# A 32-unit image pipeline written out without its loop, with a rotated stage order and other edge loads

## What was changed

`run_steps` writes every step straight, with constant semaphore targets. `STEP` begins at another place and has a partly different order, and fewer stages are issued a step early. `window_ready` becomes one semaphore for each half of the rows. For every unit but the first, SyncE waits for the edge products of the unit before, issues the loads of the next x, and then the window moves.

```diff
-    (FRONT, "gray"), (DEPTH, "aug0"), (MIX, "add4"), (MIX, "k"), (DEPTH, "top0"), (SCAN, "gnorm0"), (DEPTH, "v"), (SCAN, "gnorm1"), (FRONT, "norm"),
...
-    (SCAN, "level7"), (DEPTH, "score1"), (SCAN, "av0"), (DEPTH, "peak3"), (SCAN, "av1"),
+    (DEPTH, "slot"), (DEPTH, "scatter"), (MIX, "low"), (DEPTH, "pick"), (SCAN, "level5"), (MIX, "mus0"), (DEPTH, "select"), (SCAN, "level6"),
+    (MIX, "mus1"), (DEPTH, "gate"), (SCAN, "keep"), (DEPTH, "q"), (FRONT, "edge0"), (MIX, "add0"), (DEPTH, "k"), (MIX, "add1"), (DEPTH, "peak0"),
+    (SCAN, "level7"), (FRONT, "edge1"), (DEPTH, "peak1"), (DEPTH, "score0"), (SCAN, "av0"), (DEPTH, "peak2"), (DEPTH, "score1"), (SCAN, "av1"),
+    (FRONT, "gray"), (SCAN, "gnorm0"), (DEPTH, "v"), (MIX, "r"), (DEPTH, "peak3"), (MIX, "add4"), (SCAN, "gnorm1"), (MIX, "mus4"), (DEPTH, "top0"),
+    (MIX, "w1"), (DEPTH, "aug0"), (SCAN, "o_turn"), (MIX, "k"), (DEPTH, "cross0"), (DEPTH, "top1"), (FRONT, "norm"), (DEPTH, "aug1"), (SCAN, "out"),
...
+    (SCAN, "logit"), (DEPTH, "sum1"), (SCAN, "level3"), (FRONT, "turn"), (DEPTH, "o_turn"), (DEPTH, "key"), (DEPTH, "y"), (DEPTH, "rank"),
+    (SCAN, "near3"), (MIX, "shift"), (SCAN, "near"), (SCAN, "near4"), (SCAN, "level4"),
@@ run_steps
-    for s in range(first, min(start, last)):
-        step(None, 0, s)
-    if turns:
-        with eng.Fori(0, turns) as i:
-            step(i, 2, start)
-            step(i, 2, start + 1)
-    for s in range(start + 2 * turns if turns else min(start, last), last):
-        step(None, 0, s)
+    for s in range(min(map(lag, STEP)), units + max(map(lag, STEP))):
+        for stage in STEP:
+            u = Unit(None, 0, s - lag(stage))
+            if 0 <= u.first < units and stage in stages:
+                stages[stage](u)
@@ build
-        window_ready = event("window_ready", IMG * len(WINDOW_MOVES), 16)
+        window_ready = [event(f"window_ready{r}", IMG * len(WINDOW_MOVES) // 2, 16) for r in range(T // P)]
@@ SyncE, gray_stage
                 sp.wait_ge(*gray_ready.done(u))
+                nxt = back(u, -1)
+                if not opens(u):
+                    wait_banks(sp, Slots.filled, *[(front, back(u, 1), F_EDGE(r, 1)) for r in range(T // P)])
+                    if u.i is not None or nxt.first < units:
+                        load(nxt)
                 for img in range(1 if opens(u) else IMG):
                     fill_window(sp, img)
-                nxt = back(u, -1)
-                if u.i is not None or nxt.first < units:
+                if opens(u):
                     load(nxt)
@@ ScalarE, gray_stage
-                    wait_banks(act, Slots.filled, *[(front, back(u, 1), F_EDGE(r, 1)) for r in range(2)])
+                    for moved in window_ready:
+                        act.wait_ge(*moved.done(back(u, 1)))
@@ TensorE, edge
-                    pe.wait_ge(*window_ready.done(u))
+                    pe.wait_ge(*window_ready[r].done(u))
```

More of the change, by code:

```diff
@@ L206 @@
 STEP = [
-    (FRONT, "gray"), (DEPTH, "aug0"), (MIX, "add4"), (MIX, "k"), (DEPTH, "top0"), (SCAN, "gnorm0"), (DEPTH, "v"), (SCAN, "gnorm1"), (FRONT, "norm"),
-    (MIX, "r"), (SCAN, "o_turn"), (DEPTH, "exp0"), (DEPTH, "exp1"), (DEPTH, "cross0"), (DEPTH, "top1"), (MIX, "w1"), (MIX, "mus4"), (SCAN, "spread"),
-    (DEPTH, "value0"), (DEPTH, "aug1"), (DEPTH, "sum0"), (SCAN, "out"), (MIX, "w2"), (DEPTH, "cross1"), (SCAN, "diag"), (SCAN, "norm"),
-    (DEPTH, "exp2"), (SCAN, "totals"), (SCAN, "level0"), (DEPTH, "exp3"), (SCAN, "near0"), (MIX, "g0"), (DEPTH, "value1"), (SCAN, "level1"),
@@ L211 @@
[L211 to L214, removed]
@@ L215 @@
-    (DEPTH, "k"), (DEPTH, "peak0"), (DEPTH, "peak1"), (DEPTH, "peak2"), (DEPTH, "q"), (FRONT, "edge0"), (FRONT, "edge1"), (DEPTH, "score0"),
-    (SCAN, "level7"), (DEPTH, "score1"), (SCAN, "av0"), (DEPTH, "peak3"), (SCAN, "av1"),
+    (DEPTH, "slot"), (DEPTH, "scatter"), (MIX, "low"), (DEPTH, "pick"), (SCAN, "level5"), (MIX, "mus0"), (DEPTH, "select"), (SCAN, "level6"),
+    (MIX, "mus1"), (DEPTH, "gate"), (SCAN, "keep"), (DEPTH, "q"), (FRONT, "edge0"), (MIX, "add0"), (DEPTH, "k"), (MIX, "add1"), (DEPTH, "peak0"),
@@ new lines @@
+    (SCAN, "level7"), (FRONT, "edge1"), (DEPTH, "peak1"), (DEPTH, "score0"), (SCAN, "av0"), (DEPTH, "peak2"), (DEPTH, "score1"), (SCAN, "av1"),
+    (FRONT, "gray"), (SCAN, "gnorm0"), (DEPTH, "v"), (MIX, "r"), (DEPTH, "peak3"), (MIX, "add4"), (SCAN, "gnorm1"), (MIX, "mus4"), (DEPTH, "top0"),
+    (MIX, "w1"), (DEPTH, "aug0"), (SCAN, "o_turn"), (MIX, "k"), (DEPTH, "cross0"), (DEPTH, "top1"), (FRONT, "norm"), (DEPTH, "aug1"), (SCAN, "out"),
+    (DEPTH, "exp0"), (SCAN, "spread"), (DEPTH, "exp1"), (DEPTH, "value0"), (MIX, "w2"), (SCAN, "diag"), (SCAN, "norm"), (DEPTH, "sum0"),
@@ new lines @@
+    (SCAN, "level0"), (SCAN, "near0"), (MIX, "g0"), (DEPTH, "exp2"), (DEPTH, "cross1"), (SCAN, "level1"), (SCAN, "norm2"), (SCAN, "near1"),
+    (MIX, "g1"), (DEPTH, "exp3"), (SCAN, "totals"), (FRONT, "norm2"), (DEPTH, "value1"), (SCAN, "near2"), (SCAN, "level2"), (MIX, "v"),
+    (SCAN, "logit"), (DEPTH, "sum1"), (SCAN, "level3"), (FRONT, "turn"), (DEPTH, "o_turn"), (DEPTH, "key"), (DEPTH, "y"), (DEPTH, "rank"),
+    (SCAN, "near3"), (MIX, "shift"), (SCAN, "near"), (SCAN, "near4"), (SCAN, "level4"),
@@ L238 @@
 SHIFT = {
[L239 to L245, removed]
+    (FRONT, "gray"): -1, (MIX, "shift"): -1, (SCAN, "diag"): -1, (SCAN, "level0"): -1, (SCAN, "level1"): -1, (SCAN, "level2"): -1,
+    (SCAN, "level3"): -1, (SCAN, "level4"): -1, (SCAN, "near"): -1, (SCAN, "near0"): -1, (SCAN, "near1"): -1, (SCAN, "near2"): -1,
+    (SCAN, "near3"): -1, (SCAN, "near4"): -1, (SCAN, "spread"): -1, (SCAN, "totals"): -1, (DEPTH, "key"): -1, (DEPTH, "rank"): -1,
+    (DEPTH, "scatter"): 1,
 }
@@ L259, in run_steps @@
 def run_steps(eng, units, stages):
[L261 to L265, removed]
+    for s in range(min(map(lag, STEP)), units + max(map(lag, STEP))):
         for stage in STEP:
-            u = Unit(i, per, first - lag(stage))
-            inside = i is not None or 0 <= u.first < units
-            if inside and stage in stages:
+            u = Unit(None, 0, s - lag(stage))
+            if 0 <= u.first < units and stage in stages:
                 stages[stage](u)
-    for s in range(first, min(start, last)):
-        step(None, 0, s)
-    if turns:
-        with eng.Fori(0, turns) as i:
-            step(i, 2, start)
-            step(i, 2, start + 1)
-    for s in range(start + 2 * turns if turns else min(start, last), last):
-        step(None, 0, s)
 def build(nc, a, units):
@@ L440, in fill_window @@
                 taps_of = bass.AP(tensor=first.tensor, offset=first.offset, ap=[[list(gray[:].ap[0])[0], n], [1, 3], [1, D]])
-                eng.dma_start(window[3 * at:3 * (at + n), b, img], taps_of).then_inc(window_ready.sem, 16)
+                eng.dma_start(window[3 * at:3 * (at + n), b, img], taps_of).then_inc(window_ready[b * BLK // P].sem, 16)
         block = ctx.enter_context(nc.Block())
```

## The computation

```python
h = tok(x)      # gray = sum of 3 weighted colours; two 3x3 Scharr convolutions; (|a| + |b|) / 2
h = h + attn(layernorm(h))   # token shift, 5 mixes, r w k v g, rwkv6 scan, group norm, silu(g), @ W_o
h = h + ffn(layernorm(h))    # top_k of 128 of 256 tokens by gate, q k v, softmax, @ W_o, scatter back
```

## Baseline

| | before |
|---|---|
| median of 3 runs (lowest to highest) | 2217.58 us (2210.35 to 2223.85) |
| profiled execution: its own time, its span | 2215.32 us, 2213.3 us |
| PE (TensorE) busy | 1952.9 us, 88% |
| DVE (VectorE) busy | 1607.7 us, 73% |
| ACT (ScalarE) busy | 1254.8 us, 57% |
| POOL (GpSimd) busy | 1062.4 us, 48% |
| chain that ended last | PE 70%, issue 9%, DVE 8%, ACT 5%, POOL 5% |
| mean granted TensorE clock | 0.966 |

### Profiler output for the unedited kernel

How to read it: one execution, slowest core, us unless ns; L and a number is a source line. 1 busy time by engine, 2 the same in 40 slices (tenths; PEclk the granted TensorE clock), 3 DMA queues, 4 the chain that set the end, 5 groups by cost and what they waited for, 6 DMA issues and landing times.

```text
span 2213.3 us, 81145 instructions
## 1 busy us (share of the span) xinstructions
PE 1952.9 (88%) x32640; PEld 1293.4 (58%) x32640; DVE 1607.7 (73%) x3077; ACT 1254.8 (57%) x2305; POOL 1062.4 (48%) x1073
## 2 busy tenths in 40 slices
PE   1579998998999999898998999899898989999976
PEld 0246665665656666565666656566565656666655
DVE  0387887787768777777887868778676887787742
ACT  1356665665656556555665656566565655565541
POOL 2465455445545444544554545544554555455400
PEclk9799999999999999999999999999999999999987
DMA  4221112222111222211122211222211122210000
GB/s 143 76 77 49 62 61 67 70 70 61 39 59 54 71 70 70 61 32 59 62 70 71 61 40 51 62 70 70 62 45 55 55 69 70 70 33 12 12 12 20
DMA packets 129046, 128.61 MB, mean 58 GB/s; under 512 B 9196, under 2 KB 127660, under 8 KB 128684
## 3 DMA queue, kind: packets, MB, share of 16 engines
q1 hardware_dynamic: 126152, 120.76, 17.6%
q10 hardware_dynamic: 2532, 2.58, 0.4%
HBM read 53.45 MB, written 16.78 MB: 32 GB/s over the span
## 4 chain that ended last, share of the span: by engine, by line
PE 70%; issue 9%; DVE 8%; ACT 5%; POOL 5%; DMA 1%; SPq 1%; ACTq 1%; DVEq 0%; POOLq 0%
PE ring_psum L1105 9%; PE ring_psum L1228 6%; PE ring_psum L1085 5%; PE ring_psum L1263 5%; PE ring_psum L1156 5%; PE ring_psum L1129 4%; PE ring_psum L1302 3%; PE ring_psum L1093 3%; PE ring_psum L1211 3%; PE ring_psum L1181 3%; PE ring_psum L1254 3%; PE ring_psum L1344 3%; PE ring_psum L1271 3%; PE ring_psum L1289 2%; PE ring_psum L1323 2%
## 5 line engine op out<-in xcount | busy, mean ns | idle before, releaser
L539 POOL TENSOR_TENSOR mixed<-mixed,xT 128x512 f32<-128x512 f32 x320 | 404.9, 1299 | 597.8 <-DVE mixed L886 597.8
L919 DVE TENSOR_TENSOR r_heads<-r_heads,totals 128x1024 f32<-128x1024 f32 x192 | 271.3, 1413 | 0.0
L886 DVE SCALAR_TENSOR_TENSOR mixed<-ring_psum,vecs,delta 128x512 f32<-128x512 f32 x320 | 219.2, 743 | 49.8 <-PE ring_psum L1129 49.5
L1010 DVE TENSOR_REDUCE peak<-ring_psum 128x4 f32<-128x512 f32 x256 | 161.6, 684 | 118.5 <-PE ring_psum L1302 118.5
L917 DVE TENSOR_TENSOR rk<-rk,totals 128x256 f32<-128x256 f32 x192 | 127.4, 664 | 79.5 <-PE ring_psum L1197 55.6
L1085 PE MATMUL ring_psum<-window,band 102*32 102x512 f32 x1024 | 121.4, 616 | 49.9 <-DMA window<-gray 49.9
L607 ACT ACTIVATE xn<-h,rstd 128x256 f32<-128x256 f32 x256 | 132.5, 589 | 44.4 <-POOL rstd L499 44.4
L1289 PEld LDWEIGHTS ring_psum<-vA,AT 128*32 128x32 f32 x8192 | 88.7, 110 | 96.3 <-issue 92.5
L1197 PE MATMUL ring_psum<-r_heads,rk 128*32 128x64 f32 x5632 | 128.9, 228 | 15.4 <-DVE r_heads L919 14.4
L591 ACT ACTIVATE AT<-ring_psum 128x512 f32<-128x512 f32 x256 | 132.2, 603 | 14.4 <-PE ring_psum L1323 13.9
L570 POOL TENSOR_TENSOR o_var<-o_var,eps 128x8 f32<-128x8 f32 x64 | 13.0, 203 | 248.8 <-DVE o_var L947 248.8
(11 more groups left out here) (141 smaller groups left out, 4711.2 us busy)
## 6 DMA issues: line engine op xcount, KB each, us to landing
x_in<-in_x SPq DMA_DIRECT2D x192, 256.0 KB, 4.5
window<-gray SPq DMA_DIRECT2D x252, 102.0 KB
window<-gray SPq DMA_DIRECT2D x252, 99.0 KB
out_h<-h SPq DMA_DIRECT2D x64, 256.0 KB, 2.1
window<-gray SPq DMA_DIRECT2D x126, 3.0 KB
window<-gray ACTq DMA_DIRECT2D x4, 102.0 KB
window<-gray ACTq DMA_DIRECT2D x4, 99.0 KB
w_g<-in_w_g SPq DMA_DIRECT2D x1, 256.0 KB
```

The lines of the kernel that those rows point to most:

```text
L539: g.tensor_tensor(m, m, sel(u, xT)[:, f, :, 1:T + 1], ALU.add).then_inc(mixed_ready.sem, 1)
L886: w.scalar_tensor_tensor(mixed[i % (NMIX - 1)][:, f], mix.bank(u, k)[:], x_bias(i, f), delta[:, f], ALU.add, ALU.mult).then_inc(mix.drain( ...
L919: w.tensor_tensor(r_right, r_right, view(t, at, [[0, NH], [2, blocks], [0, H]]), ALU.mult).then_inc(decayed.sem, 1)
L1010: w.tensor_reduce(view(peak, img * FC * P + 2 * DH * g, [[P, FC], [DH, 2]]), scores, AX.X, ALU.max).then_inc(depth.drain(u, D_SCORE(n)), 1)
```

## Forecast, written ahead of the run

TensorE, 88% busy, was taken to bound the kernel. From 2217.6 us, 70 came off for the seams and 5 for the new order, and 3 went back for the other engines: about 2145 us, range 2112 to 2175 us.

## On the chip

Change in run time: -5.6%.

The changed kernel takes 2093.5 us (median of 4, 2087.7 to 2096.7) against 2216.8 us for the kernel before: ratio 0.944, 95% interval 0.9405 to 0.9476, 123 us faster. The profiled execution spans 2092.3 us. The forecast was 2145 us with a range of 2112 to 2175 us, so the direction held and the size did not.

What follows compares the result with a forecast made beforehand.

Steps and rivals of the forecast that it cites:

- TensorE bounds the steady stretch: Whole span: TensorE is 88% busy and no other engine passes 73%, so its standing or slow time counts.
- The seam costs 4.1 us of waiting and 1.7 us of slow w_k products, 70 us over the loop: Between loop turns, at w_k: 50 to 54 us of waiting and about 20 us of slow matmuls go, 70 to 74 us.
- The new order gains 5 us: TensorE's short waits for o_att and key, 45.2 us in all: some go, others come, 5 us gained.
- the emptying: Pipeline's fill and drain: about the same depth from gray to scatter is kept; no term in the sum.
- Three us back since the other engines lose time to catch up: Without seams the other engines have less time to catch up with TensorE, so 3 us is put back.
- The edge waits and the earlier x come to nothing: Split window semaphore and earlier x loads: little in steady state, perhaps 5 us cost for unit 1, together counted as nothing.
- The rival: instructions arrive late all along a straight program: Each of 32 units pays a 4.1 us gap, 132 us against 54; about 2310 us. Slower by over 0.5%: chance 0.04.

## Review

### Why the prediction missed

The main cause of the result is the removed loop. Written straight, with nothing else changed, the kernel took 2120.8 us against 2221.0 us: 100 of the 123 us. The cost goes with the number of seams, a seam being the passage from one turn of the loop to the next. With turns of four steps in place of two, so 7 of 13 turns fewer, the kernel took 2169.2 us, 51.8 us less. A turn's seam costs 7.4 to 8.1 us by these numbers. The share of the loop depends on what is taken first: with the new order already in, removing the loop gave 60 us (2144.1 to 2083.8), and the order alone, with the loop kept, 77.

Two terms of the forecast were too small and carried the time out of its range: the seams, 30 us short, and the new order, 32 us short. A step or full step here is the time from one unit's y product (weights f_o) to the next unit's.

- **TensorE bounds the steady stretch.** Right. After the change it is 92% busy and DVE, the next, 78%.
- **The seam costs 4.1 us of waiting and 1.7 us of slow w_k products, 70 us over the loop.** Mechanism right, size 30 us short. The part that was read was read well: the issue wait ahead of the product with w_k was 49.6 us and is gone, and with the loop alone removed the busy time of the w_k products fell from 81.2 to 63.4 us, 17.8 us. The granted clock during w_k, in the turn that was looked at, was 0.53. The forecast stopped at the first product behind the gap. A turn also held a second issue wait of about 1.2 us ahead of the attention product of vA and AT (19.6 us for "issue" in all, 5.9 us when straight), and the f_v product just behind w_k ran slow too in most turns (68.2 to 62.5 us). By sums: written straight, TensorE lost 57.6 us of idle and 40.3 us of busy time, where the forecast had 50 to 54 and 20. The cheap way to see it was in the trace of before: one turn of two steps took about 131 us there, two steps outside the loop 123 to 124 us, a difference of 7 to 8 us against the 5.8 us that the wait and the slow product add up to.
- **The new order gains 5 us.** This step failed: it was 37 us on the straight program (2120.8 to 2083.8 us). About 26 us came from the full steps (61.6 to 60.7 us each, in 28). There TensorE's waits for o_att, key and r_heads, 62.7 us together, gave way to waits for o_attT, r_heads and o_att of 20.4 us. About 13 us came from the last three units as the pipeline empties, less 3 us at its start. The forecast had the 45 us of waits for o_att and key before it and guessed that most would come back; it also took the emptying as unchanged since the depth was. With the loop kept the order is worth 77 us, because its seam is cheaper, 5.0 us a turn; 12 turns of it against 13 of 7.7 us are 40 us. On the straight program that part is gone.
- **Three us back since the other engines lose time to catch up.** Did not happen: TensorE's short waits for o_att and key were 46.9 us and those for r_heads 15.8 us in the straight kernel, 45.2 and 14.4 us before.
- **The edge waits and the earlier x come to nothing.** Wrong in its balance. With the split wait the first edge products start 10 us earlier (33.7 us in place of 43.6 us), but the loads of x ahead of the small moves that fill `window` cost more: with the moves put first again the changed kernel took 2076.4 us, 17 us less. The forecast saw 5 us of this, for unit 1, and the first y product does come 5.5 us later; it missed that every full step pays 0.4 us or more. The whole edge part costs about 10 us (2083.8 us without it), by ratios of 0.9391 and 0.944 whose intervals just overlap.
- **The rival: instructions arrive late all along a straight program.** Did not happen. The issue waits ahead of the products of w_k, (vA, AT), (v, A) and (v, A_far) were 92 us before and 29.4 us in the straight kernel. That a taken branch is dear and straight code is not is also what the Trainium skill says (Runtime: NRT & Kernel Launch, Instruction fetch mechanics): fetching runs ahead only in sequence, and a branch to a place outside the buffer has to wait for a fetch. The traces agree as far as they go: gaps of 3.2 to 4.9 us from one turn to the next, none of that kind in straight code, and in each of the 28 gaps of three looped kernels at least one packet of the instruction queue q8 moves. That TensorE waits for it, none of the runs shows.

So the sum should have read: 100 from the seams, 37 from the order, 10 back for the loads. The remainder to the measured 123 us is the 4 us by which the kernel before differed between the two sessions.

What stays open: which moves in the order win, and why the loads ahead of the moves lengthen the full steps. An attempt to win the o_att and key waits in the old order by moving two stages, the turn of o_att and the v product (weights w_v), took 2307.8 us. The v product no longer covered DVE's work on `before`, so TensorE waited 2.65 us there in each unit and ran slower behind, and the turn now waited for xn.

### What to carry to other kernels

Price a loop's seam by whole turns, not by its largest wait: a turn less two steps written straight, from the same trace, holds the gap, the slow products behind it and what comes back a step later. Where a seam, a load or a wait can stand at another place in the order, its cost can change with the order (7.7 or 5.0 us here), so parts of a change that both touch it don't add. Before a stage is moved away from a wait, ask which wait that stage has been covering.

### What was not expected of the hardware

- In the kernel with the two moved stages, 9 of the 32 y products ran at half speed, 3.78 us against 1.99. In the one looked at, TensorE had waited 0.51 and 1.43 us before the clock fell (0.64 from 1041.6 to 1043 us) and 0.69 us behind. The granted clock was 0.66 in the ten microseconds around it (columns as in the windows above):

```profile
1040.00:1050.00 10.00, 7.88 (x39) 6.39 (x28) 6.15 (x11) 3.92 (x8) 4.32 (x3) 0.66 0.63 195
```

- A straight program of 32 units (77,727 instructions in the trace) shows single issue waits of up to 2.4 us on TensorE, but no regular long one; the loop of two steps had one of about 4.1 us from each turn to the next, the loop of four one of 4.8 us.
- Six loads of 256 KB ahead of the small moves in a queue cost 17 us in 2090 although TensorE hardly waits for the window in the steady state; part of it is seen as issue waits of TensorE.
